# A quarter-size filler tile for TensorE and a last store halved between two queues

## The diff under test

The filler tile has 128 columns in place of 512. A filler product reads it four times over as its moving side, so it still writes 512 columns. Seven fillers stand at the start in place of six. The fourth and last store is cut into two halves of 64 partitions: SyncE stores the first, ScalarE waits for the same result and stores the second, and SyncE waits for five stores in all.

```diff
-        filler = sb("filler", [P, 512], BF16)
+        filler = sb("filler", [P, P], BF16)
...
-            for m in range(KD):
-                for hf in range(2):
-                    cut = slice(hf * HN, (hf + 1) * HN)
-                    sp.wait_ge(res_done, 2 * m + hf + 1)
-                    sp.dma_start(out[m][:, cut], res[:, m, cut]).then_inc(stored, 16)
-            sp.wait_ge(stored, 16 * 2 * KD)
+            for piece in range(2 * KD - 1):
+                m, cut = piece // 2, slice(piece % 2 * HN, (piece % 2 + 1) * HN)
+                sp.wait_ge(res_done, piece + 1)
+                sp.dma_start(out[m][:, cut], res[:, m, cut]).then_inc(stored, 16)
+            sp.wait_ge(res_done, 2 * KD)
+            sp.dma_start(out[KD - 1][0:P // 2, HN:T], res[0:P // 2, KD - 1, HN:T]).then_inc(stored, 16)
+            sp.wait_ge(stored, 16 * (2 * KD + 1))
...
+            act.wait_ge(res_done, 2 * KD)
+            act.dma_start(out[KD - 1][P // 2:P, HN:T], res[P // 2:P, KD - 1, HN:T]).then_inc(stored, 16)
...
-                    nc.tensor.matmul(ps[:, bank, :], filler[:, 0:P], filler[:, :], start=True, stop=True)
+                    nc.tensor.matmul(ps[:, bank, :].rearrange("p (r c) -> p r c", c=P), filler[:, :],
+                                     filler[:, :].unsqueeze(1).to_broadcast([P, 4, P]), start=True, stop=True)
...
-            keep_warm(B_TR, 6)
+            keep_warm(B_TR, 7)
```

## The program it belongs to

```python
h = _L0_tok_ref(x, W)                               # patches @ W
h = concatenate([cls_tok, h], axis=1)
h = h + _L0_attn_ref(_layernorm(h), slope_rate, qkvu_w, qkvu_b, out_w, out_b, theta)
h = h + _L0_ffn_ref(_layernorm(h), w1, b1, w2, b2)  # int8 weights, uint8 activations
return h
```

## Where the time went without the edit

| | |
|---|---|
| time, median of 3 runs | 74.69 us (74.63 to 75.2) |
| the profiled execution: time, span | 74.9 us, 73.1 us |
| PE busy | 66.2 us, 91% of the span |
| DVE busy | 53.3 us, 73% |
| ACT busy | 39.6 us, 54% |
| fillers on PE | 21, 6.8 us busy |
| granted TensorE clock | 1.00 |

### One profiled run, no edit

One profiled execution on the slowest core, in us unless ns is written; L12 is line 12 of the kernel. 1 busy time (PEld: TensorE's weight loads), 2 busy tenths in 40 slices (PEclk: granted clock), 3 DMA queues, 4 the chain that ended last, 5 costly groups with the idle time before them and its releaser, 6 DMA issues.

```text
span 73.1 us, 1528 instructions
## 1 busy us (share of the span) xinstructions
PE 66.2 (91%) x541; PEld 50.9 (70%) x543; DVE 53.3 (73%) x128; ACT 39.6 (54%) x76; POOL 33.5 (46%) x81
## 2 busy tenths in 40 slices
PE   2999999999798999999799899999998889889940
PEld 1268688787497999999588696879566354477720
DVE  0064057478791999969996889995996699969970
ACT  3369900859547306626066229534455659999500
POOL 7000199351951049799800399008947680223000
PEclk9999999999999999999999999999999999999999
DMA  0999999999500059928899900390000000000044
GB/s 8 269 392 362 391 318 364 415 408 427 215 4 0 9 115 241 263 59 165 222 222 134 214 3 9 62 212 13 0 0 0 0 9 0 0 0 0 0 166 166
DMA packets 8935, 10.70 MB, mean 146 GB/s; under 512 B 4704, under 2 KB 7520, under 8 KB 8672
## 3 DMA queue, kind: packets, MB, share of 16 engines
q1 hardware_dynamic: 8784, 10.57, 48.9%
q10 hardware_dynamic: 144, 0.04, 0.4%
HBM read 6.53 MB, written 0.61 MB: 98 GB/s over the span
## 4 chain that ended last, share of the span: by engine, by line
PE 43%; DVE 11%; ACT 9%; issue 4%; DVEq 0%; ACTq 0%
PE ps L981 17%; ACT rotT L654 8%; PE ps L1036 7%; PE ps L1071 6%; PE ps L1052 4%; PE ps L1243 4%; DVE y L952 3%; DVE h L809 2%; PE ps L1062 1%; DVE mxh L837 1%; DVE hmx L926 1%; PE ps L1225 1%; PE ps L1094 1%; ACT xn L543 1%; DVE fr L915 1%
## 5 line engine op out<-in xcount | busy, mean ns | idle before, releaser
L988 PE MATMUL ps<-fr,xraw 128*128 128x256 f32 (+1 forms) x36 | 8.4, 379 | 0.0
L973 PE MATMUL ps<-filler 128*128 128x512 bf16 x21 | 6.8, 451 | 1.6 <-POOL filler L366 1.3
L385 POOL TENSOR_TENSOR rstd<-veps,minus_half 128x1 f32<-128x1 f32 (+2 forms) x9 | 5.5, 612 | 5.0 <-DVE veps L691 4.1
L771 DVE TENSOR_TENSOR rot<-act_qk,trig 128x592 f32<-128x592 f32 x8 | 5.9, 780 | 1.6 <-ACT act_qk L562 1.6
L988 PEld LDWEIGHTS ps<-fr,xraw 128*128 128x128 f32 (+1 forms) x36 | 6.2, 177 | 1.1
L988 PE MATMUL ps<-fr 128*128 128x256 f32 x24 | 6.9, 447 | 0.0
L654 ACT ACTIVATE rotT<-ps,deq_relu 128x592 f32<-128x592 f32 x8 | 6.0, 855 | 1.5 <-DVE hmx L926 1.5
L988 PEld LDWEIGHTS ps<-fr 128*128 128x128 f32 x24 | 5.3, 228 | 2.2 <-DMA fr<-front 1.3
L385 POOL TENSOR_TENSOR rrms<-rms,minus_half 128x1 f32<-128x1 f32 x5 | 2.7, 550 | 8.1 <-DVE rms L800 4.3
L683 DVE SCALAR_TENSOR_TENSOR h<-small,ps 128x256 f32<-128x256 f32 (+1 forms) x5 | 2.4, 479 | 5.4 <-PE ps L988 5.4
L392 POOL TENSOR_SCALAR mask<-decay,small 111x296 f32<-111x296 f32 x3 | 3.0, 1029 | 6.8 <-DMA small<-early 6.8
(11 more groups left out here) (132 smaller groups left out, 152.7 us busy)
## 6 DMA issues: line engine op xcount, KB each, us to landing
rotT<-rot SPq DMA_DIRECT2D x8, 296.0 KB, 4.1
wq<-w_qkvu SPq DMA_DIRECT2D x2, 512.0 KB, 9.3
w1s<-w SPq DMA_DIRECT2D x1, 1024.0 KB, 11.8
w2s<-w SPq DMA_DIRECT2D x1, 1024.0 KB, 13.8
fr<-front SPq DMA_DIRECT2D x1, 768.0 KB, 6.4
xraw<-patches SPq DMA_DIRECT2D x2, 384.0 KB, 7.1
out<-y SPq DMA_DIRECT2D x4, 148.0 KB, 1.8
fr<-front SPq DMA_DIRECT2D x1, 512.0 KB, 4.0
```

Of the source, the lines that this page charges most:

```text
L385: return nc.gpsimd.tensor_tensor(dst, src, minus_half[0:n, 0:dst.shape[1]], ALU.pow)
L771: V.tensor_tensor(rot[:, x, cs, :, hf * HN:(hf + 1) * HN].rearrange("p k (b n) -> p k b n", n=N), act_qk[:, x, :, :].rearrange("p k (b n) ...
L973: nc.tensor.matmul(ps[:, bank, :], filler[:, 0:P], filler[:, :], start=True, stop=True)
L988: last = nc.tensor.matmul(ps[0:n, acc_bank("tok", i), 0:D], x_k(i, k), wtok_k(k), start=k == 0, stop=k == KF - 1)
```

## A guess before measuring

The prediction took the loads to set the pace at the front (0 us) and the last store's path to bound the tail (half its issue, 0.17 us, saved): 74.69 - 0.17, about 74.5 us, between 74.1 and 74.9.

## Measured

The kernel now needs 0.71% more time.

The changed kernel takes 75.1 us (median of 13 runs, 74.35 to 75.67) against 74.66 us before (13 runs, 73.96 to 75.2). The ratio is 1.0071, with a 95% interval of 1.0043 to 1.0099: slower by 0.0071 x 74.66 = 0.53 us. The forecast was 74.5 us, between 74.1 and 74.9. Ratios here leave out executions well above the fastest of their kernel as disturbed, so with this scatter a ratio and the quotient of two medians can differ.

The account below looks back on a forecast made before the run.

Parts of the forecast that it names:

- The step that failed: At the tail, the last store halved by partitions: issues side by side, same path to memory, about 0.17 us saved.
- The rival that was named: At the tail, ScalarE's queue lands late, 1.6 us more, giving 76.3 us; slower by over 1% had chance 0.04.
- The front: Fillers before the first load: seven end near 4.1 us, a 0.45 us wait at 8.12 takes up shifts; counted 0.

## Looking back

### Why the prediction was wrong

**The cause.** The last store, cut into two halves of 64 partitions, takes longer than the whole store did. From VectorE's last result to the end of the span the kernel before needed 2.27 us and the changed one 2.72 us, 0.45 us more; the measured loss is 0.53 us (ratio 1.0071, interval 1.0043 to 1.0099). With the split store alone the tail was 2.8 us; with the fillers alone it was 2.3 us and the time level with before (ratio 0.9993, interval 0.9954 to 1.0032). The time of the split store alone (ratio 1.0023, interval 0.9984 to 1.0063) does not settle it; the cause rests on the tails.

**The step that failed** was the one on the tail: the prediction took the path to memory to stay the same for halves, had them issued side by side, and counted half of the issue, about 0.17 us, as saved. The issue did not halve, it grew: 0.54 and 0.55 us for 64 partitions against 0.33 to 0.39 us for 128. The two issues did begin at the same moment, so being side by side was right, and nothing was won by it. The landings went from 1.8 us to 2.0 and 2.3 us. The term was forecast as -0.17 us and was +0.45 us in the trace.

**What the 0.45 us consists of.** With the last store halved by tokens, 128 partitions on each of the two queues, the issues were 0.37 to 0.39 us, the later landing 2.0 us and the tail 2.5 us, about 0.2 us more than with one whole store. Whether the second store or the rows of half the length cost this, no run separates. The rest, about 0.25 us, comes with the cut by partitions: the issue is 0.17 us longer, SyncE's half begins to move 1.2 us after its issue began and ScalarE's 0.3 us after that, where a whole store on ScalarE's queue began to move after 0.9 us. A half alone moved at 193 GB/s, both together at 290 GB/s, and the kernel before shows 267 and 387 GB/s in stretches of its whole stores. The Trainium skill's page "SBUF — State Buffer", section "Door 1: The DMA port swizzle", says that the upper and the lower 64 partitions lie behind different halves of the memory's 16 DMA ports, so that one half alone reaches 8; the rates of this trace agree in direction, 193 GB/s with one half in motion and 290 GB/s with both. Its page "DMA: Bandwidth & Descriptors", section "Rules for kernel authors", advises against two transfers to disjoint partition halves, since they share the same engines and serialize, and for one transfer of 128 partitions; the trace agrees in the main, as the halves moved together for about 0.2 of 0.8 us and landed after 2.0 and 2.3 us against 1.8 us.

**The rival that was named** had the direction and not the reason. It had ScalarE's queue landing late, at 76.3 us. With the last store whole on that queue the issue took 0.36 us, the landing 1.8 us and the tail 2.2 us. And with both halves on SyncE's queue, one behind the other, each issue still took 0.55 to 0.59 us, the tail grew to 3.1 us and the time to 75.52 us. The queue was not at fault; the cutting of the store was.

**The front**, where the filler tile was made smaller and a seventh filler added, **was right in its sum**, 0 us, within the 0.3 us to which the run with the fillers alone resolves it. The memset took 0.20 us where 0.13 us was estimated, and the seven fillers ended at 4.15 us where 4.1 us was. The reason was only partly right. It leaned on a wait for the third chunk of the front tile, and on loads that do not move. The wait does set the pace: in all seven executions whose trace shows it, before and after the change and with every cut of the store, VectorE's last result came 62.70 to 62.74 us after that wait ended. But the loads do move from one execution to the next: the chunk was awaited until 8.12 us before the change, and with the same seven fillers until 8.44 us in one execution, with the last result at 71.18 us, and until 7.29 us in another, with the last result at 70.00 us. These are the two waits:

```profile
8.44 2.46 PEld L990 LDWEIGHTS ps<-fr 128*128 128x128 f32 x12 [0.74 <-DMA fr<-front]
```
```profile
7.29 2.46 PEld L992 LDWEIGHTS ps<-fr 128*128 128x128 f32 x12 [0.27 <-DMA fr<-front]
```

With the fillers alone TensorE's weight loads ran from 4.02 to 10.44 us without a wait. The 0.25 us by which VectorE was done earlier in the profiled execution belong to this scatter: the wait for the third chunk ended 0.27 us earlier there.

**A row before the change could have widened the range.** The transfers that rearrange the rotated queries and keys also read 64 partitions, and their issue in the kernel before is listed as follows, with that of a load to 128 partitions (ns min/median/max):

```profile
L351 SPq DMA_DIRECT2D rotT<-rot x8: 590/617/1227, 24.9 to 35.4; - x8
L340 SPq DMA_DIRECT2D wq<-w_qkvu x2: 635/641/647, 4.2 to 4.8; - x2
```

The transfers of 64 partitions are four times as large as a half of the last store, and this load of 128 partitions was issued no faster, so the row proves nothing about the partition count. But it was a row with 64 partitions, and the prediction scaled the issue of the whole store and named no slower one.

### What to carry to other kernels

Where a single store ends the kernel, halving it pays only if issue and landing go down with its size, and here they did not: the whole store of 148 KB landed in 1.8 us, and no way of cutting it landed sooner than that. If it must be cut, keep all 128 partitions and cut along the row (tail 2.5 us here, against 2.72 us for halves of partitions). Do not price a new DMA shape by scaling the issue of another one: half of 0.33 to 0.39 us was counted here, and 0.54 us was measured.

### What was not expected of the hardware

The issue of a store took 0.33 to 0.39 us with 128 partitions, 0.37 us with 96 and 0.38 us with 32, but 0.54 to 0.59 us with 64, on either queue and with or without a neighbour. Why 64 stands out was not found. In the run with 96 and 32 partitions, a single execution, the later of the two landings took 2.2 us, although the parts were only 111 and 37 KB; both queues still moved packets after 71.6 us, and the trace does not tell which of the two landed last.
